# Mixture-of-experts kernel: the first expert layer as one plain float32 product in place of three float32r products on split weights and tokens

**Profiler page.** How to read it: one execution, slowest core, us unless ns; L and a number is a source line. 1 busy time by engine, 2 the same in 40 slices (tenths; PEclk the granted TensorE clock), 3 DMA queues, 4 the chain that set the end, 5 groups by cost and what they waited for, 6 DMA issues and landing times.

```text
span 582.3 us, 7412 instructions
## 1 busy us (share of the span) xinstructions
PE 396.8 (68%) x1710; PEld 286.7 (49%) x1710; DVE 293.6 (50%) x1136; ACT 265.2 (46%) x568; POOL 318.3 (55%) x351
## 2 busy tenths in 40 slices
PE   1476465565574220099999999999999999993000
PEld 1465465465474220066666666666666666661000
DVE  3588888898887533023333333333333333321795
ACT  3467565474574100054444444444444444440553
POOL 4011477777777777403555555555555555566454
PEclk9968785686777555579999999999999999998555
DMA  7554326341111114465655666665666655511997
GB/s 228 169 173 163 105 73 204 100 142 47 52 50 47 50 50 157 139 210 168 183 190 189 188 186 194 177 194 185 184 191 194 186 188 182 182 60 50 290 340 235
DMA packets 88346, 91.65 MB, mean 157 GB/s; under 512 B 8712, under 2 KB 69808, under 8 KB 88304
## 3 DMA queue, kind: packets, MB, share of 16 engines
q1 hardware_dynamic: 79216, 72.42, 41.3%
q0 software_dynamic: 9088, 18.76, 9.3%
HBM read 60.02 MB, written 31.13 MB: 157 GB/s over the span
## 4 chain that ended last, share of the span: by engine, by line
PE 53%; POOL 12%; DVE 12%; issue 7%; ACT 7%; SPq 4%; DMA 4%; POOLq 0%; ACTq 0%; DVEq 0%
PE bank L858 22%; POOL rows_dram L374 11%; PE bank L848 6%; PE bank L850 6%; PE bank L851 6%; ACT xn L424 3%; PE bank L840 3%; PE bank L864 3%; SPq L308 3%; PE bank L802 2%; DMA y_buf<-y_dram 2%; PE bank L788 2%; SPq L316 1%; POOL y_dram L382 1%; PE bank L795 1%
## 5 line engine op out<-in xcount | busy, mean ns | idle before, releaser
L382 POOL DMA_INDIRECT y_dram<-y_sb,dest x156 | 151.2, 969 | 144.4 <-DVE y_sb L753 105.8
L487 ACT ACTIVATE act_h<-bank,b_cols 128x512 f32<-128x512 f32 x156 | 107.1, 687 | 139.5 <-PE bank L851 139.0
L858 PE MATMUL bank<-act_h,w_now 128*128 128x512 f32 x312 | 158.8, 592 | 0.0
L374 POOL DMA_INDIRECT rows_dram<-pay,row_i x128 | 126.7, 990 | 46.1 <-issue 36.5
L848 PE MATMUL bank<-xT_hi,w_now 128*128 128x512 f32 x156 | 123.9, 794 | 0.7 <-ACT xT_hi L477 0.7
L724 DVE TENSOR_TENSOR xT_lo<-bank,xT_hi 128x512 fp32r<-128x512 f32 x39 | 27.0, 692 | 114.2 <-ACT xT_hi L477 114.2
L745 DVE TENSOR_SCALAR yT<-bank,b_cols 128x512 f32<-128x512 f32 x39 | 29.3, 751 | 73.3 <-PE bank L858 73.3
L850 PE MATMUL bank<-xT_lo,w_now 128*128 128x512 f32 x156 | 62.7, 402 | 0.0
L851 PE MATMUL bank<-xT_hi,w_now 128*128 128x512 f32 x156 | 62.0, 398 | 0.0
L858 PEld LDWEIGHTS bank<-act_h,w_now 128*128 128x128 f32 x312 | 55.8, 189 | 11.6 <-issue 1.4
L788 PE MATMUL bank<-ident,xn 128*128 128x128 f32 x64 | 15.5, 387 | 51.0 <-ACT xn L424 51.0
(11 more groups left out here) (133 smaller groups left out, 621.0 us busy)
## 6 DMA issues: line engine op xcount, KB each, us to landing
w_now<-w_dram SPq DMA_DIRECT2D x39, 512.0 KB, 4.8
xg<-rows_dram SPq DMA_DIRECT2D x39, 260.0 KB, 3.5
w_now<-in_L_ffn_W_dram SPq DMA_DIRECT2D x39, 256.0 KB, 2.7
y_buf<-y_dram SPq DMA_DIRECT2D x32, 256.0 KB, 4.6
x_all<-in_x_dram SPq DMA_DIRECT2D x16, 256.0 KB, 4.4
adj_ring<-in_adj_dram SPq DMA_DIRECT2D x16, 256.0 KB, 3.7
w_dram<-w_parts SPq DMA_DIRECT2D x8, 512.0 KB, 3.9
out_dram<-x_all SPq DMA_DIRECT2D x16, 256.0 KB, 4.6
```

What stands on the lines that cost most here:

```text
L374: pool.indirect_dma_start(rows_dram, bass.IndirectOffsetOnAxis(ap=row_i[:, k, j * G + g:j * G + g + 1], axis=0), pay[:, j % SLOTS, g, :], ...
L382: pool.indirect_dma_start(y_dram, bass.IndirectOffsetOnAxis(ap=dest[:, i % DESTS, t:t + 1], axis=0), y_sb[:, i % YS, t, :], None).then_inc ...
L487: act.activation(act_h[:, i % 2, c], bank[1 + c][:], ACT.Gelu, bias=column(b1_cols, which_expert, c)).then_inc(gelu_done, 1)
L858: pe.matmul(acc, w2_now[:, q % WS, c * P:(c + 1) * P], act_h[:, q % 2, c], start=c == 0, stop=c == C - 1).then_inc(out_done, 1)
```

**Timings so far.**

| what | value |
|---|---|
| time, median of 3 runs | 584.42 us (584.24 to 585.73) |
| profiled execution | 584.07 us, span 582.3 us |
| busy: PE, PEld, DVE, ACT, POOL | 396.8, 286.7, 293.6, 265.2, 318.3 us |
| PE busy and granted clock, 60 to 150 us | 52.47 of 90.00 us, 0.72 |
| PE busy and granted clock, 275 to 450 us | 175.00 of 175.00 us, 1.00 |
| GpSimd L355, x8 | mean 1.27 us; starts at 26.18, 35.03, 43.81, 51.97, 61.05, 87.20, 88.56, 111.38 us |
| ScalarE L463, x8 | 0.63 us each |
| GpSimd L374 row sends, x128 | 0.97 us and 0.30 us of issue each, from 66.67 to 241.25 us |
| fetch of `w1_now`, x39 | 512.0 KB, median 4.8 us to landing |

**Reference program.**

```python
# x, adj: (64, 128, 128); W1: (8, 128, 512), W2: (8, 512, 128); all float32
x = x + gnn(layernorm(x), adj, W, a)     # attention over the graph, 128 x 128 for each of 64 graphs
xf = layernorm(x).reshape(-1, 128)       # 8192 tokens
top_w, top_i = top_k(xf @ Wg + bg, 2)    # 2 of 8 experts
top_w = softmax(top_w)
w_dense = sum(one_hot(top_i, 8) * top_w[..., None], axis=1)
out = 0
for e in range(8):
    h = gelu(xf @ W1[e] + b1[e])
    out = out + w_dense[:, e:e+1] * (h @ W2[e] + b2[e])
x = x + out
```

**Modification.**

`w_dram`, the splitting of the weights and of the turned tokens, and their buffers and semaphores are gone. `w1_now` and `xT` are plain float32; both layers' weights are fetched from the inputs; each chunk of the first layer is one product. The removed declarations of semaphores are left out here.

```diff
@@ -50,7 +50,6 @@
             return ctx.enter_context(nc.semaphore(name))
 
         rows_dram = nc.dram_tensor("rows_dram", (E * REGION + SPARE * QUAD, ROW), F32, kind="Internal").ap()
-        w_dram = nc.dram_tensor("w_dram", (E, P, 2, H), F32, kind="Internal").ap()
         y_dram = nc.dram_tensor("y_dram", (K * T + (E + E) * QUAD, D), F32, kind="Internal").ap()
         y_load = y_dram[0:K * T, :].rearrange("(k b g n) d -> b k n g d", k=K, g=G, n=N)
 
...
@@ -67,7 +66,7 @@
         w_gate = sb("w_gate", [P, E])
         b_gate = sb("b_gate", [P, E])
         WS = 3
-        w1_now = sb("w1_now", [P, WS, 2, H], F32R)
+        w1_now = sb("w1_now", [P, WS, H])
         w2_now = sb("w2_now", [P, WS, H])
         b_rows = sb("b_rows", [E * C + E, P])
         b1_cols = sb("b1_cols", [P, E, C])
...
@@ -87,12 +86,7 @@
         xe = sb("xe", [P, G, D])
         xn2T = sb("xn2T", [P, G, N])
         act_h = sb("act_h", [P, 2, C, QUAD])
-
-        WR = 2
-        w_raw = sb("w_raw", [P, WR, H])
-        w_parts = sb("w_parts", [P, WR, 2, H], F32R)
-        xT_hi = sb("xT_hi", [P, 2, QUAD], F32R)
-        xT_lo = sb("xT_lo", [P, 2, QUAD], F32R)
+        xT = sb("xT", [P, 2, QUAD])
 
         stats = sb("stats", [P, G, 6])
         stats2 = sb("stats2", [P, G, 6])
...
@@ -250,14 +241,6 @@
                 sp.dma_start(some(x_all, t), x_dram[t]).then_inc(x_in[t % XS], 16)
                 wait(sp, mask_made, t - RING + 1)
                 sp.dma_start(adj_ring[:, t % RING], adj_dram[t]).then_inc(adj_in[t % RING], 16)
-                e = t - 3
-                if 0 <= e < E:
-                    wait(sp, w_low, e - WR + 1)
-                    sp.dma_start(w_raw[:, e % WR], W1[e]).then_inc(w_in[e % WR], 16)
-                e = t - 5
-                if 0 <= e < E:
-                    sp.wait_ge(w_low, e + 1)
-                    sp.dma_start(w_dram[e], w_parts[:, e % WR].bitcast(F32)).then_inc(w_out[e % WR], 16)
                 if t == 0:
                     sp.dma_start(b_rows[0:E * C, :], b1.rearrange("e (c p) -> (e c) p", p=P)).then_inc(bias_in, 16)
                     sp.dma_start(b_rows[E * C:E * C + E, :], b2).then_inc(bias_in, 16)
...
@@ -280,8 +263,6 @@
                 sp.wait_ge(sent[s], 16 * K * G * used(s))
             sp.wait_ge(pads_out, 16 * E)
             sp.wait_ge(spare_out, 16)
-            for r in range(WR):
-                sp.wait_ge(w_out[r], 16 * E // WR)
             for i in range(NQ):
                 if i % 4 == 0:
                     sp.load(regs[i % 8:i % 8 + 4], start_i[0:1, i:i + 4])
...
@@ -294,8 +275,7 @@
                              rows_dram[bass.ds(at, QUAD), :].rearrange("(p t) c -> p (t c)", t=TILES)).then_inc(xg_in[s], 16)
                 whose = sp.snap(of_expert[i % 4], min_val=0, max_val=E - 1)
                 wait(sp, pre_done, (i - WS + 1) * C)
-                sp.dma_start(w1_now[:, i % WS].rearrange("p k h -> p (k h)").bitcast(F32),
-                             w_dram[bass.ds(whose, 1)].rearrange("o p k h -> (o p) (k h)")).then_inc(w1_here[i % WS], 16)
+                sp.dma_start(w1_now[:, i % WS], W1[bass.ds(whose, 1)].rearrange("o p h -> (o p) h")).then_inc(w1_here[i % WS], 16)
                 wait(sp, out_done, (i - WS + 1) * C)
                 sp.dma_start(w2_now[:, i % WS].rearrange("p (c d) -> p c d", d=D),
                              W2[bass.ds(whose, 1)].rearrange("o (c p) d -> p (o c) d", p=P)).then_inc(w2_here[i % WS], 16)
...
@@ -349,11 +329,6 @@
             pool.wait_ge(tables_made, 1)
 
             for t in range(STEPS):
-                e = t - 2
-                if 0 <= e < E:
-                    pool.wait_ge(w_high, e + 1)
-                    pool.tensor_tensor(w_parts[:, e % WR, 1], w_raw[:, e % WR], w_parts[:, e % WR, 0].bitcast(F32), ALU.subtract
-                                       ).then_inc(w_low, 1)
                 if t == 3:
                     pool.wait_ge(spare_out, 16)
                     pool.tensor_scalar(pad[:, :, :, TOKEN], pad[:, :, :, TOKEN], float(E * QUAD), None, ALU.add
...
@@ -456,11 +431,6 @@
                         last = act.activation(h_sb[:, j % 2, 2 * b:2 * b + 2, :], bank[3 + b][:, 0:2 * (D + 1)].rearrange(
                             "p (g d) -> p g d", g=2), ACT.Copy)
                     last.then_inc(h_copied, 1)
-                e = t - 2
-                if 0 <= e < E:
-                    wait(act, w_out[e % WR], 16 * (e // WR))
-                    act.wait_ge(w_in[e % WR], 16 * (e // WR) + 16)
-                    act.activation(w_parts[:, e % WR, 0], w_raw[:, e % WR], ACT.Copy).then_inc(w_high, 1)
                 if has(4):
                     j = t - 4
                     act.wait_ge(x2T_done, j + 1)
...
@@ -471,12 +441,12 @@
             act.activation(gap[:], gap[:], ACT.Exp).then_inc(gap_exp, 1)
             act.wait_ge(experts_known, 1)
             regs = [act.alloc_register(f"bias_of{i}") for i in range(8)]
-            def turned_high(q):
+            def turned(q):
                 act.wait_ge(gT_done, q + 1)
                 wait(act, pre_done, (q - 1) * C)
-                act.activation(xT_hi[:, q % 2], bank[0][:], ACT.Copy).then_inc(gT_high, 1)
-
-            turned_high(0)
+                act.activation(xT[:, q % 2], bank[0][:], ACT.Copy).then_inc(gT_copied, 1)
+
+            turned(0)
             for i in range(NQ):
                 if i % 4 == 0:
                     act.load(regs[i % 8:i % 8 + 4], expert_i[0:1, i:i + 4])
...
@@ -487,7 +457,7 @@
                     act.activation(act_h[:, i % 2, c], bank[1 + c][:], ACT.Gelu, bias=column(b1_cols, which_expert, c)
                                    ).then_inc(gelu_done, 1)
                     if c == 1 and i + 1 < NQ:
-                        turned_high(i + 1)
+                        turned(i + 1)
 
             act.wait_ge(gates_made, 1)
             for j in range(NB):
...
@@ -718,11 +688,6 @@
             dve.tensor_tensor(gate[:, 1, :], gap[:], gate[:, 0, :], ALU.mult).then_inc(gates_made, 1)
 
             regs = [dve.alloc_register(f"bias2_of{i}") for i in range(8)]
-            def turned_low(q):
-                dve.wait_ge(gT_high, q + 1)
-                wait(dve, pre_done, (q - 1) * C)
-                dve.tensor_tensor(xT_lo[:, q % 2], bank[0][:], xT_hi[:, q % 2].bitcast(F32), ALU.subtract).then_inc(gT_low, 1)
-
             def find_dest(q):
                 s = q % LOADS
                 dve.wait_ge(xg_in[s], q // LOADS * 16 + 16)
...
@@ -733,7 +698,6 @@
                 dve.tensor_tensor(dest[:, q % DESTS], which[:, q % 2], xg[:, s, :, TOKEN], ALU.add).then_inc(dest_made, 1)
 
             find_dest(0)
-            turned_low(0)
             for i in range(NQ + 2):
                 if i % 4 == 0 and i < NQ:
                     dve.load(regs[i % 8:i % 8 + 4], expert_i[0:1, i:i + 4])
...
@@ -745,7 +709,6 @@
                     dve.tensor_scalar(yT[:, q % 2], bank[5 + q % 2][:], b2_cols[:, bass.ds(of_expert, 1)], None, ALU.add
                                       ).then_inc(yT_copied, 1)
                 if i + 1 < NQ:
-                    turned_low(i + 1)
                     find_dest(i + 1)
                 if q >= 0:
                     dve.wait_ge(y_done, q + 1)
...
@@ -835,7 +798,7 @@
 
             def turn(q):
                 pe.wait_ge(xg_in[q % LOADS], q // LOADS * 16 + 16)
-                wait(pe, gT_low, q)
+                wait(pe, gT_copied, q)
                 for t in range(TILES):
                     last = pe.transpose(bank[0][:, t * P:(t + 1) * P], xg[:, q % LOADS, t, 0:D], ident[:])
                 last.then_inc(gT_done, 1)
...
@@ -843,12 +806,8 @@
             def up(q, c):
                 wait(pe, gelu_done, (q - 1) * C + c + 1)
                 hidden = slice(c * P, (c + 1) * P)
-                w_high_c, w_low_c = (w1_now[:, q % WS, k, hidden] for k in range(2))
                 pe.wait_ge(w1_here[q % WS], q // WS * 16 + 16)
-                pe.matmul(bank[1 + c][:], w_high_c, xT_hi[:, q % 2], start=True, stop=False)
-                pe.wait_ge(gT_low, q + 1)
-                pe.matmul(bank[1 + c][:], w_high_c, xT_lo[:, q % 2], start=False, stop=False)
-                pe.matmul(bank[1 + c][:], w_low_c, xT_hi[:, q % 2], start=False, stop=True).then_inc(pre_done, 1)
+                pe.matmul(bank[1 + c][:], w1_now[:, q % WS, hidden], xT[:, q % 2], start=True, stop=True).then_inc(pre_done, 1)
 
             def down(q, c):
                 acc = bank[5 + q % 2][:]
...
@@ -867,7 +826,7 @@
             turn(0)
             for i in range(NQ + 2):
                 if i < NQ:
-                    pe.wait_ge(gT_high, i + 1)
+                    pe.wait_ge(gT_copied, i + 1)
                 for c in range(C):
                     if i < NQ:
                         up(i, c)
```

More of the change, by code:

```diff
@@ L170, in gat_moe @@
         const_in, bias_in = sem("const_in"), sem("bias_in")
-        w_in = [sem(f"w_in{i}") for i in range(WR)]
-        w_out = [sem(f"w_out{i}") for i in range(WR)]
```

(3 more changed lines are left out.)

**Estimate beforehand.** The prediction took TensorE to bound the expert stage and a ScalarE, TensorE and VectorE chain to set GpSimd's row sends before it. It summed 584.4 + 25 - 9 = 600 us, range 595 to 606.

**Outcome.** Change in run time: +2.8%.

The changed kernel took 601.43 us (median, 599.73 to 602.73) against 585.08 us for the kernel before on the same chip: ratio 1.0276, 95% interval 1.0238 to 1.0314. It is slower by 2.8%, about 16 us.

The account below looks back on a forecast made before the run.

Parts of the forecast that it names:

- The new product costs what the other plain float32 product of the same shape costs: Expert stage, TensorE: one plain float32 first-layer product priced at 0.86 us like L858, replacing three float32r products of 0.70 us.
- All of the extra time is on the chain, +25 us: Expert stage: +0.16 us for each of 156 chunks, about +25 us, all of it on the chain.
- The smaller fetch, the missing remainder on VectorE and the shorter wait for it give nothing: Expert stage: fetching 256 KB for 512 KB and dropping VectorE's remainder are hidden behind TensorE, giving about nothing.
- Ahead of the stage about 9 us are saved: Attention and routing stage: removing GpSimd subtractions that stretch VectorE operations saves roughly 7 us, removing ScalarE copies 2.
- The prediction's lower case: Attention and routing stage: GpSimd's row sends, 1.27 us apart, become the limit sooner, leaving a saving of about 5 us.
- The strongest way to the other side: Expert stage: L858's 0.86 us might contain the type change, leaving only the earlier saving, 575 us; chance small (faster 0.04).

**Why the prediction was right, and where a term was off.**

The main cause is the price of the first layer's product on TensorE. Before, a chunk's first layer was three float32r products, 0.23 + 0.24 + 0.23 us in the chain of waits; afterwards it is one plain float32 product of 0.86 us, behind a second-layer product of 0.86 us in both kernels. That makes a chunk 1.71 instead of 1.56 us, and a quad of four chunks and two turnings 7.74 instead of 7.11 us. From the first turning of tokens on TensorE (the transposes that open the expert stage) to the second-layer product behind the last first-layer product the stage went from 277.49 to 302.07 us: +24.6 us, with TensorE busy without a gap at a granted clock of 1.00 in the middle of the stage in both. Against it stand 8 us saved ahead of the stage; 24.6 - 8.0 is 16.6, and the medians differ by 16.35 (585.08 to 601.43).

**The new product costs what the other plain float32 product of the same shape costs.** Right. The prediction took 0.86 us from the second layer's rows, and the trace after has 0.86. The Trainium skill, "FP8 and Floating Point Precision", section "TensorE Precision Notes", says that true float32 makes four passes through the array. The trace comes near it: 0.86 us is 3.7 times the 0.235 us of one float32r product of the same 512 columns. Three of those therefore cost less than one plain product. That a float32r product is a single pass is not shown by any run here.

**All of the extra time is on the chain, +25 us.** Right; measured +24.6. The pieces agree too: the first five chunks, some of them at the lower granted clock, cost +0.73 us together (from the first turning to the first second-layer product 8.84 us before, 9.57 after), and the other 151 cost +23.85, which is 0.158 each. With the old splitting put back, so that the stage began at the same time as before, the new stage alone cost +23.4 us.

**The smaller fetch, the missing remainder on VectorE and the shorter wait for it give nothing.** Right. Nothing in the stage shows a gain from them. TensorE was busy for 100.00 of 100.00 us (350 to 450 us) before and after, with a DMA share of 0.61 before and 0.43 after.

**Ahead of the stage about 9 us are saved, some 7 by VectorE operations that GpSimd's subtractions stretched, 2 by ScalarE's copies.** Right in cause and sign, a little high in size. The last row send ended 7.98 us sooner (241.25 to 233.27). Without the copies and subtractions but with all three products and as much weight data written to DRAM the kernel took 575.71 us against 584.58, and the last send ended 8.2 us sooner. With the eight ScalarE copies alone put back into the changed kernel the last send ended 1.2 us later (602.02 us); with eight GpSimd subtractions alone put back (of the weights from themselves, 1.04 us each instead of 1.27), 8.2 us later (608.52 us). The same loads of the weights ran in both, so they are not what makes the difference. Put back together, with the store, they cost 8.1 and not the sum, 9.4. The two prices do not add; where they overlap stays open.

How the subtraction does it can be read in the trace of the kernel before, in the timeline of VectorE and GpSimd (start us, us, engine, line):

```profile
51.97 1.27 POOL L355 TENSOR_TENSOR w_parts<-w_raw,w_parts 128x512 fp32r<-128x512 f32 x1 [6.74 <-ACT w_parts L463]
52.06 1.21 DVE L600 TENSOR_SCALAR shift<-leaky 128x4 f32<-128x4 f32 x1
```

Four elements per partition take VectorE 1.21 us, and it ends at 53.27, 0.03 us behind GpSimd (53.24). Elsewhere this operation takes 0.15 us. The Trainium skill, "SBUF — State Buffer", section "Who interferes with whom", says that the two engines share one pair of ports, that the instruction which comes first holds it to its end while the other is blocked, and that this concerns VectorE's operations in a two-port mode, and those with two SBUF inputs when GpSimd reads SBUF. The runs agree on the blocking: a subtraction of 1.04 us stretched `shift` by 0.74 to 0.78 us, a GpSimd copy of 0.61 us by 0.30 to 0.33, each time up to the end of GpSimd's operation. `shift` has a single tensor input, so by that section it would have to be in a two-port mode; no trace here shows an operation's mode.

The prediction's lower case, that GpSimd's own row sends become the limit sooner and leave only 5 us, did not come true, but such a limit is near. Of the 7.98 us, 3.86 were there at the first row send (66.67 to 62.81) and the rest came between the first and the last. The 128 sends at about 1.27 us need 163 us at least; from the first to the end of the last they took 174.6 us before and 170.5 after.

**The strongest way to the other side: plain float32 products in an unbroken row cost no more than the 0.70 us of the three, 575 us.** It did not happen. After the change both layers' products are plain float32, in an unbroken row, and each costs 0.86 us. Nor did the three contain a price for the change of type: with one of them left out a chunk shrank from 1.56 to 1.32 us, just one product.

Sum: predicted 584.4 + 25 - 9 = 600, measured 601.43. The saving, 8 instead of 9, is the term that was off, by 1 us; the rest of the difference is within the spread of the executions (599.73 to 602.73).

**What to carry to other kernels.**

Price a change of matmul type from rows of the same shape in the same chain: here one plain float32 product of 512 columns cost 0.86 us and a float32r product 0.235, so replacing three by one, with fewer instructions, fewer bytes and less work on every other engine, made the kernel slower. Where TensorE was busy without a gap, what the other engines and the DMA saved beside it was worth nothing.

Look for VectorE operations whose longest duration is many times their median. If they end together with a GpSimd operation, the chain pays for what is left of that operation when VectorE arrives, even if nobody waits for its result. Here eight subtractions of 1.04 us cost the chain 8.2 us. Eight GpSimd copies of 0.61 us cost 1.1 us, no more than eight ScalarE copies of 0.63 us (1.2 us), so first see which of the stretched operations are on the chain.

**What the runs showed of the hardware that was not expected.**

A GpSimd copy of 128x512 (0.61 us) cost the whole kernel far less than a subtraction of the same size (1.04 us): with eight of them the last row send came 1.1 us later instead of 8.2 us, though a copy is more than half as long. Part of this shows in the traces. Added up, VectorE's operations were stretched by about 7 us with the subtractions and about 2 with the copies, as only what is left of GpSimd's operation when VectorE arrives counts. Two subtractions in a row held one VectorE operation for both (2.58 us instead of 0.30); two copies in a row did not (0.36, and 0.62 for the next two-input operation instead of 0.16). Two of the four `shift` operations that the copies stretched were not on the chain. Why the sends moved by 1 us more than the stretches with the subtractions, and by 1 us less with the copies, stays open.

The start of the expert stage does not repeat exactly. With the same code, TensorE took 9.57 us from the first turning to the first second-layer product in the changed kernel and 8.43 us where the splitting had been put back. Both began the stage at a granted clock of 0.50, the lower level of 1.2 GHz, and both made four transposes and two chunks' products before the second turning. That turning then took 0.85 us in the changed kernel, still at 0.50, and 0.44 us in the other, already at 2.4 GHz. What shifts the moment was not tried.
